# A vision tower in one kernel: bursts of two images in the middle iterations, one ring of four PSUM banks, and a reordered first iteration

## What was changed

In iterations 1 to 6 the position and score products of two images are issued together at slots 0 and 4, and the weighted values of two images together at slots 2 and 6, the second of the two in `pt_ps`. The score banks join the bank table as banks 4 and 5: in those iterations the even image's position products and the odd image's scores use them, and every other product takes the next of the four other banks in program order. `PLAN` is laid out anew for this. In the prologue and iteration 0 the loads of `b_in`, `w_o` and `w_out` are issued after the load of quad 1's rows, GpSimd's work is reordered, two idle products (`keep_streaming`) go, the first output product is made in two pieces, and a bias add moves to iteration 1.

```diff
-PRE_BANKS, POST_BANKS = (0, 1), (2, 3)
+SCORE_BANKS = (4, 5)
-LAG_SUMS, LAG_PROBS, LAG_VALUES = 1, 2, 3
+LAG_SUMS, LAG_PROBS, LAG_VALUES, LAG_PAIR = 1, 2, 3, 5
 PLAN = {
-    (0, 0): [("wo", 0)],
-    (0, 1): [("xt", 0)],
-    (1, 0): [("wo", 1), ("qk", 0), ("qk", 1)],
-    (1, 1): [("qk", 2), ("qk", 3), ("qk", 4)],
-    (1, 2): [("qk", 5)],
-    (2, 0): [("qk", 6), ("qk", 7)],
-    (2, 2): [("wo", 2), ("norm2", 0)],
-    (3, 0): [("v", 0), ("norm2", 1)],
-    (3, 2): [("v", 1)],
-    (4, 0): [("x2t", 0)],
-    (4, 1): [("v", 2), ("bias", 0)],
-    (5, 0): [("up", 0), ("up", 1)],
+    (0, 0): [("xt", 0)],
+    (0, 1): [("wo", 0)],
+    (1, 0): [("qk", 0), ("qk", 1), ("qk", 2)],
+    (1, 1): [("qk", 3), ("qk", 4)],
+    (2, 1): [("qk", 5), ("qk", 6), ("qk", 7)],
+    (2, 2): [("wo", 1)],
+    (3, 0): [("wo", 2), ("norm2", 0)],
+    (3, 1): [("v", 0)],
+    (3, 2): [("norm2", 1)],
+    (4, 0): [("v", 1)],
+    (4, 1): [("x2t", 0), ("v", 2), ("bias", 0)],
+    (4, 2): [("norm1", 0)],
+    (5, 0): [("up", 0), ("up", 1), ("norm1", 1)],
     (5, 1): [("up", 2), ("up", 3)],
     (5, 2): [("up", 4), ("up", 5)],
-    (6, 1): [("down", 0), ("norm1", 0)],
-    (7, 0): [("down", 1), ("norm1", 1)],
-    (7, 2): [("down", 2)],
+    (6, 0): [("down", 0)],
+    (6, 1): [("down", 1)],
+    (7, 1): [("down", 2)],
 }
 PLAN_FIRST = {
...
-    (5, 0): [("v", 1), ("bias", 0)],
+    (5, 0): [("v", 1)],
...
-FIRST_WO, LAST_WO = (7, 0), (7, 1)
+FIRST_WO, FIRST_REST, FIRST_BIAS, LAST_WO = (7, 0), (7, 2), (0, 1), (7, 1)
+FIRST_CHUNKS = 4
...
     if q == 0 and (slot, part) == FIRST_WO:
-        items.append(("wo", q, 0))
+        items.insert(0, ("wo", q, 0))
+    if q == 0 and (slot, part) == FIRST_REST:
+        items.append(("wo_rest", q, 0))
+    if q == 1 and (slot, part) == FIRST_BIAS:
+        items.append(("bias", q, 0))
...
+def paired(q, slot):
+    return not edge(q) and slot % 4 == 0
+def valued(q, slot):
+    return not edge(q) and slot % 4 == 2
 def probs_ahead(q, slot):
-    return slot % 2 == 0 and not edge(q) and slot != GELU_AT[q] + 1
-def rel_image(q, slot):
-    if slot % 2 or q + slot // 4 >= NQ:
-        return None
-    return q + slot // 4, (slot // 2 + 2) % G
+    return paired(q, slot)
+def rel_images(q, slot):
+    if slot % 2 or q + slot // 4 >= NQ or valued(q, slot):
+        return []
+    first = q + slot // 4, (slot // 2 + 2) % G
+    return [first, (first[0], first[1] + 1)] if paired(q, slot) else [first]
+def score_images(q, slot):
+    if slot % 2 or valued(q, slot):
+        return []
+    return [slot // 2, slot // 2 + 1] if paired(q, slot) else [slot // 2]
...
     for q, item in product_order():
-        if q in (None, 0):
+        pair = q is not None and q < NQ and not edge(q)
+        if item[0] == "scores" and not (pair and item[2] % 2 == 0):
+            ring = SCORE_BANKS
+        elif item[0] == "rel" and pair and item[2] % 2 == 0:
+            ring = SCORE_BANKS
+        else:
             ring = tuple(range(BANKS))
-        elif q >= NQ - 1:
-            ring = POST_BANKS + PRE_BANKS
-        else:
-            ring = PRE_BANKS if item[0] in ("xt", "qk", "v", "rel") else POST_BANKS
...
+            load_quad(1, 1)
+            sp.dma_start(b_in[:, :], ins["b_in"]).then_inc(ld["bin"], 16)
+            sp.dma_start(w_o[:, :, :]...).then_inc(ld["o"], 16)
+            sp.dma_start(w_out[:, :, :]...).then_inc(ld["out"], 16)
             store_band(0, 0)
...
             for q in range(NQ):
-                if q > 0:
+                if q == NQ - 1:
                     skew(q, 2)
                     skew(q, 3)
+                elif q > 0:
+                    skew(q, 2, 3)          # both stores, then both loads
...
             split(1)
+            work["norm1"](1, 1, 0)         # GpSimd
             split(2)
-            work["norm1"](1, 1, 0)
             pool.wait_ge(ld["const"], 32)
+            pool.wait_ge(ln1_step, 18)
             bias(0, 0, 0)
...
             pe.wait_ge(idle_set, 1)
-            keep_streaming(3)
+            keep_streaming(2)
...
             def iteration(q, par):         # TensorE
                 for slot in range(HALVES):
-                    if not edge(q):
-                        weighted_values(lagged(q, par, slot, LAG_VALUES))
-                    where = rel_image(q, slot)
-                    if where is not None:
-                        rel(where[0], where[0] % 2, where[1])
-                    content(lagged(q, par, slot, 0))
+                    for quad, img in rel_images(q, slot):
+                        rel(quad, quad % 2, img)
+                    for img in score_images(q, slot):
+                        content(q, par, img)
                     if edge(q):
                         weighted_values(lagged(q, par, slot, LAG_VALUES))
+                    if valued(q, slot):
+                        weighted_values(lagged(q, par, slot, LAG_PAIR))
+                        weighted_values(lagged(q, par, slot, LAG_VALUES), pt_ps)
                     if probs_ahead(q, slot):
                         probs_transpose(lagged(q, par, slot, LAG_PROBS))
                     dense(work, q, slot, 0)
                     dense(work, q, slot, 1)
+                    if valued(q, slot):
+                        pe.wait_ge(ot_evac, image(lagged(q, par, slot, LAG_VALUES))[0] + 1)
                     if not probs_ahead(q, slot):
                         probs_transpose(lagged(q, par, slot, LAG_PROBS))
                     dense(work, q, slot, 2)
...
             pe.wait_ge(p_done, 2)
-            keep_streaming(1)
             bias_bands()
...
             def iteration(q, par):         # VectorE
                 for slot in range(HALVES):
                     late_sums = slot == GELU_AT.get(q, HALVES)
+                    sums_behind = not edge(q) and slot < 2
+                    for quad, img in rel_images(q, slot):
+                        rel(quad, quad % 2, img)
+                    if paired(q, slot):
+                        for img in score_images(q, slot):
+                            scores_add(q, img)
+                    if not late_sums and not sums_behind:
+                        prob_sums(lagged(q, par, slot, LAG_SUMS))
...
```

More of the change, by code:

```diff
@@ L191, in edge @@
     return q in (0, NQ - 1)
+def paired(q, slot):
+    return not edge(q) and slot % 4 == 0
+def valued(q, slot):
+    return not edge(q) and slot % 4 == 2
 def probs_ahead(q, slot):
-    return slot % 2 == 0 and not edge(q) and slot != GELU_AT[q] + 1
-def rel_image(q, slot):
-    if slot % 2 or q + slot // 4 >= NQ:
-        return None
-    return q + slot // 4, (slot // 2 + 2) % G
+    return paired(q, slot)
[8 more added lines that the diff above has]
+    return [slot // 2, slot // 2 + 1] if paired(q, slot) else [slot // 2]
 def bank_uses(kind, q, n):
-    count = {"xt": KC, "qk": 1, "v": 2, "rel": 2, "wo": 1, "x2t": KC, "up": 1, "down": 1}.get(kind, 0)
+    count = {"xt": KC, "qk": 1, "v": 2, "rel": 2, "scores": 2, "wo": 1, "x2t": KC, "up": 1, "down": 1}.get(kind, 0)
     return [(kind, q, n, part) for part in range(count)]
@@ L218, in product_order @@
         for slot in range(HALVES):
-            where = rel_image(q, slot)
-            if where is not None:
+            for where in rel_images(q, slot):
                 yield q, ("rel", *where)
+            for img in score_images(q, slot):
+                yield q, ("scores", q, img)
             for part in range(3):
@@ L365, in build @@
         pt_ps, ot_ps = psum("pt_ps"), psum("ot_ps")
-        work_ps = [psum(f"work_ps{b}") for b in range(BANKS)]
+        work_ps = [psum(f"work_ps{b}") for b in range(BANKS)] + s_ps
         tok_ps = [work_ps[0], work_ps[1], work_ps[2], work_ps[3], s_ps[0], ot_ps]
@@ L407, in build @@
         ln2_rstd_step = sem("ln2_rstd_step")
[L408 to L412, removed]
+        work_full = [sem(f"work_full{b}") for b in range(BANKS)] + [sem("st_full0"), sem("st_full1")]
+        work_evac = [sem(f"work_evac{b}") for b in range(BANKS)] + [sem("st_evac0"), sem("st_evac1")]
         shifted_done = [sem("shifted_done0"), sem("shifted_done1")]
@@ L545, in load_band @@
                 sp.wait_ge(raw_wr[n % RAW_RING], RAW_LANDED * (n // RAW_RING + 1))
-                for half in range(2):
-                    wait(sp, st_evac[half], n - REL_RING + 1)
+                if n >= REL_RING:
+                    for half in range(2):
+                        evacuated(sp, "scores", (n - REL_RING) // G, (n - REL_RING) % G, half)
                 for a, b in R_READS:
@@ L550, in load_band, with skew @@
                                  r_skewed[n, a:b]).then_inc(rel_ld[n % REL_RING], 16)
-            def skew(q, img):
-                store_band(q, img)
-                load_band(q, img)
+            def skew(q, *images):
+                for img in images:
+                    store_band(q, img)
+                for img in images:
+                    load_band(q, img)
             def store_quad(q, tiles=range(len(TILES))):
```

(66 more changed lines are left out.)

20 lines of the change are left out of this document (9 added, 11 removed).

## The program it belongs to

```python
h = concat([cls_tok, patches8 @ W0 + b0, patches16 @ W1 + b1, patches32 @ W2 + b2], axis=1)   # 32 x 85 x 192
x = layernorm(h)
q = (x @ Wq) * K ** -0.5; k = x @ Wk; v = x @ Wv            # 8 heads, per image
content = einsum('bhtk,bhsk->bhts', q + r_w_bias, k)
r_k = positional_features(positions) @ Wrk                   # 169 relative positions
rel = relative_shift(einsum('bhtk,rhk->bhtr', q + r_r_bias, r_k))
h = h + (softmax(content + rel) @ v) @ Wo + bo
h = h + gelu(layernorm(h) @ in_weight.T) @ out_weight
```

## Where the time went without the edit

| what | value |
|---|---|
| time, median of 3 | 409.85 us |
| the profiled execution: its time, its span | 410.12 us, 408.0 us |
| TensorE (PE) matmuls busy | 390.7 us, 96% of the span |
| VectorE (DVE) busy | 259.8 us, 64% |
| ScalarE (ACT) busy | 176.5 us, 43% |
| GpSimd (POOL) busy | 91.8 us, 22% |
| chain that ended last, by engine | PE 83%, DVE 7%, issue 3%, DMA 2% |

### Its profile

One profiled execution on the slowest core, in us unless ns is written; L12 is line 12 of the kernel. 1 busy time (PEld: TensorE's weight loads), 2 busy tenths in 40 slices (PEclk: granted clock), 3 DMA queues, 4 the chain that ended last, 5 costly groups with the idle time before them and its releaser, 6 DMA issues.

```text
span 408.0 us, 15488 instructions
## 1 busy us (share of the span) xinstructions
PE 390.7 (96%) x6562; PEld 358.1 (88%) x6562; DVE 259.8 (64%) x678; ACT 176.5 (43%) x356; POOL 91.8 (22%) x125
## 2 busy tenths in 40 slices
PE   8999979979999999999999999999999998999897
PEld 4997969969989999999999898999998997898787
DVE  1126468986748675796759674967588575874521
ACT  0032536433572347433762357244733475337431
POOL 3013722321222122311312121302231131231200
PEclk9999989989999999999999999999999999999999
DMA  8967765641434243422443143414442234320000
GB/s 304 392 176 212 248 153 137 169 106 44 115 84 106 55 102 96 110 72 54 103 117 91 45 120 86 106 37 111 107 97 64 57 76 118 88 64 11 12 17 26
DMA packets 43700, 43.72 MB, mean 107 GB/s; under 512 B 27040, under 2 KB 35568, under 8 KB 43536
## 3 DMA queue, kind: packets, MB, share of 16 engines
q1 hardware_dynamic: 41312, 39.30, 37.2%
q10 hardware_dynamic: 2288, 3.41, 2.4%
q0 software_dynamic: 32, 0.02, 0.0%
HBM read 20.11 MB, written 14.27 MB: 84 GB/s over the span
## 4 chain that ended last, share of the span: by engine, by line
PE 83%; DVE 7%; issue 3%; DMA 2%; SPq 1%; ACT 1%; POOL 1%; POOLq 0%; DVEq 0%; ACTq 0%
PE work_ps L784 11%; PE work_ps L896 11%; PE work_ps L937 10%; PE work_ps L922 10%; PE work_ps L798 8%; PE work_ps L810 7%; PE ot_ps L882 7%; PE s_ps L851 5%; PE work_ps L751 5%; PE pt_ps L864 5%; DMA h_in<-h_scratch 2%; PE pt_ps L708 2%; PE work_ps L769 1%; PE work_ps L907 1%; DVE arena_r L1206 1%
## 5 line engine op out<-in xcount | busy, mean ns | idle before, releaser
L669 POOL TENSOR_TENSOR arena_p<-arena_p,precip 85x340 f32<-85x340 f32 x64 | 48.0, 750 | 221.3 <-DVE precip L1240 221.3
L1238 DVE TENSOR_REDUCE psums<-arena_p 85x4 f32<-85x340 f32 x64 | 31.5, 492 | 42.1 <-ACT arena_p L1019 41.9
L1019 ACT ACTIVATE arena_p<-shifted 85x340 f32<-85x340 f32 x64 | 30.4, 486 | 62.1 <-DVE shifted L1229 62.0
L896 PE MATMUL work_ps<-w_o,arena_o 128*114 128x192 f32 (+1 forms) x288 | 51.2, 327 | 1.3 <-ACT arena_o L1037 1.3
L937 PE MATMUL work_ps<-w_out,hid 128*114 128x192 f32 (+1 forms) x288 | 51.3, 329 | 0.1
L1206 DVE TENSOR_TENSOR arena_r<-work_ps,rel_bias 85x464 f32<-85x464 f32 x64 | 37.7, 629 | 18.7 <-PE work_ps L810 18.7
L896 PEld LDWEIGHTS work_ps<-w_o,arena_o 128*114 128x114 f32 (+1 forms) x288 | 46.0, 178 | 1.7 <-issue 1.6
L937 PEld LDWEIGHTS work_ps<-w_out,hid 128*114 128x114 f32 (+1 forms) x288 | 45.9, 178 | 1.3 <-issue 0.9
L1028 ACT COPY arena_p<-pt_ps 85x340 f32<-85x340 f32 x64 | 27.9, 435 | 43.5 <-PE pt_ps L864 43.3
L882 PE MATMUL ot_ps<-arena_p,arena_v 85*32 85x85 f32 x1536 | 35.2, 238 | 1.8 <-ACT arena_p L1028 1.8
L1229 DVE TENSOR_TENSOR shifted<-st_sb,smax 85x340 f32<-85x340 f32 x64 | 35.2, 550 | 2.2
(11 more groups left out here) (121 smaller groups left out, 750.6 us busy)
## 6 DMA issues: line engine op xcount, KB each, us to landing
r_scratch<-arena_r SPq DMA_DIRECT2D x64, 116.0 KB
arena_r<-r_scratch SPq DMA_DIRECT2D x32, 212.5 KB
arena_v<-v_tiles SPq DMA_DIRECT2D x16, 240.0 KB
arena_v<-v_tiles SPq DMA_DIRECT2D x16, 144.0 KB
r_scratch<-arena_r SPq DMA_DIRECT2D x32, 58.0 KB
out_h<-y_sb SPq DMA_DIRECT2D x16, 85.5 KB
h_scratch<-arena_p SPq DMA_DIRECT2D x14, 96.0 KB, 2.1
h_in<-h_scratch SPq DMA_DIRECT2D x14, 85.5 KB
```

The costliest lines, as they stand in the source:

```text
L669: nc.gpsimd.tensor_tensor(probn[:, buf], prob[:, buf], precip[:, buf].unsqueeze(2).to_broadcast([T, HH, T]), ALU.mult).then_inc(probn_done, 1)
L896: last = nc.tensor.matmul(bank[0:rows, 0:D], ot_sb[:, c, t0:t0 + rows], w_o[:, c, :], start=(c == 0), stop=(c == OC - 1))
```

## Measured

Slower: a run takes 3.4% more time than it did.

The changed kernel takes 422.36 us, the median of four executions (421.86 to 427.5), against 410.14 us, the median of four executions of the kernel before. The ratio is 1.0336, with a 95% interval of 1.0282 to 1.0389. The forecast was 404.0 us.

The account below looks back on a forecast made before the run. The prediction took TensorE to bound the kernel and the gain to come from the front: 2.5 + 2 + 1 us, plus 0.5 for the middle, gives 6 us off 409.85, so 404.0 us, range 399.5 to 409.5.

Parts of the forecast that it names:

- the term of 0.5 us of gain: Middle iterations: bursts save only switches between kinds of product, 0 to 2 us over six iterations, counted as 0.5 us.
- The strongest way to slower: Every burst: odd image's scores wait for VectorE, 0.5 us in twelve bursts, as much behind; about 412 us; slower 0.11.
- the gain of 6: Whole kernel: front and middle terms, 2.5 + 2 + 1 + 0.5, taken as 6 us off 409.85.
- its two waits: Front: TensorE's waits for quad 2's normalized rows (2.3 us) and the first output product's evacuation (2.1 us).
- the sum of 5.5: Front: the terms of 2.5 and 2 us for two waits and 1 us for idle products.
- The term of 2.5 us: Front: earlier row load and held-back GpSimd bias add save 2.5 of about 3.5 us at quad 2's normalized rows.
- The first wait: Front: TensorE's wait of 2.3 us for the normalized rows of the second quad.
- the terms of 2.5 and 1 us: Front: 2.5 us from quad 2's normalized rows; 1 us from one idle product fewer at start and before bias bands.
- The term of 2 us: Front: wait for first output product's evacuation and slow products behind; 2 of about 3.5 us saved, even image leaving the ring.

## Looking back

### Why the prediction was wrong

The kernel became slower because the bursts and their new plan ask for operands sooner, or make them later, than ScalarE, VectorE and the DMA queue can meet, and TensorE pauses more inside the bursts. From the start of iteration 1 to the end it takes 339.6 us in the trace instead of 322.6 (1.0 us of the difference is work moved behind that mark). With the reordered prologue and iteration 0 (the front) alone, without bursts, this part takes 323.5 us. With three orders changed in the burst kernel (the transposes of the second normalization ahead of ScalarE's table load; the position scores that iteration 1 reads back from DRAM ahead of the value moves, the transfers of the value tiles; and the value moves of iterations 2 to 6 behind the burst of slot 4), this falls to 328.0 us and the time from 422.36 to 412.03 us, ratio 1.0044 to the kernel before (0.9999 to 1.0089). So these three orders are the main cause: they bring back 11.6 of the 17.0 us in the trace. Each alone, they bring the ratio of 1.0336 to 1.0183, 1.031 and 1.0289 in this order; only the first is clear of the noise. What the bursts cost or gain without the new plan was not run.

- **"TensorE is busy 43.86 of 44 us, the products stay the same, so bursts can only save switches, 0 to 2 us."** This step failed, and with it the term of 0.5 us of gain: from iteration 1 to the end the kernel lost 16.0 us in the trace. A full TensorE tells that nothing waits now; it is no evidence that nothing will wait in a new order. The products did stay the same (390.3 us busy for 390.7), and with the three orders changed the one iteration without pauses was even shorter, 43.12 us, where a usual iteration before took 43.65. But each engine walks the new order, and the prediction looked only at TensorE's banks. The slack of each operand against its first reader had to be read, engine by engine.
- **The new plan's place for the transposes of the second normalization.** The prediction didn't look at it. In the old order ScalarE copied them and then loaded its table for the gelu (1.28 us). In the new order the table load stands ahead, and VectorE's subtraction in front of the same operand takes 2.16 us instead of 0.51 in each of iterations 1 to 6, beside a normalization and a bias add on GpSimd. TensorE waits 0.7 to 0.9 us in each of six iterations: 0.7 where the table load ended last, 0.9 where the subtraction did. With this one entry moved back the kernel took 417.98 us, ratio 1.0183 instead of 1.0336. It is the largest single cause that a run shows in the time.
- **The band of the second image.** The position scores of an image go through DRAM and come back as a band. The prediction gave these transfers no term. Two images at once need the second band some ten us sooner. In iteration 1 it was late by 3.0 us, TensorE waited 3.4 us, and the granted clock was 0.62 in the 6.5 us behind that. With the bands ahead of the value moves iteration 1 fell from 50.5 to 47.1 us in the trace; the time, 423.38 us, shows no gain.
- **Pauses inside the bursts.** TensorE stopped inside score products for 4.8 us in four pauses, against 0.9 before. The two longest come at the same place in the products in each of the six burst kernels. Without the large transfers held back they took 1.41 to 1.74 and 1.84 to 2.27 us in four traces, with them held back 1.13 and 1.29, 0.93 and 1.48 us in two. A reading that fits is that the fetch of instructions is late when 192 products follow one another, 16 to 19 ns from one to the next: one transfer of an instruction queue stands in the two us ahead of each of the two pauses, in the changed kernel and with the moves held back. Which engine it serves is not shown, and no run changed the fetch alone, so this is argued, and only the part that the large transfers add is shown.
- **"The strongest way to slower: the odd image's scores wait for VectorE to empty the banks, about 412 us."** The slower side came, and this mechanism was not the one. That wait came once, 0.8 us in iteration 1. The banks were free in time in all other bursts. The sum was also too small: 0.5 us and as much again in twelve bursts is 12 us, and with the gain of 6 taken off it gives about 416 us, not 412.
- **The front: 2.5 and 2 us for its two waits, 1 us for idle products.** In the trace the front gained 3.5 us, like for like, of the sum of 5.5, and in that of the front alone 4.3. The term of 2.5 us failed. The first wait, 2.26 us before, stayed at 2.35: the rows came earlier and VectorE began to normalize at 50.20 instead of 52.82 us, but GpSimd's weight split now ran beside it, and three operations took 3.95 us instead of 2.02.

```profile
52.82 2.02 DVE L1172 TENSOR_SCALAR xn<-h_in,ln_mv,ln_rstd 114x192 f32<-114x192 f32 x3 [1.24 <-POOL ln_rstd L654]
```

```profile
50.20 3.95 DVE L1215 TENSOR_SCALAR xn<-h_in,ln_mv,ln_rstd 114x192 f32<-114x192 f32 x3 [1.25 <-POOL ln_rstd L682]
```

  The last position product of iteration 0 starts at 73.75 us in the changed kernel and at 72.90 with the front alone, against 74.33 before, so the terms of 2.5 and 1 us gave 0.6 and 1.4 us together; with the third idle product put back it starts at 74.34, and nothing is left. The term of 2 us was too small: the wait in front of iteration 1 went whole, with its low clock, and from that last position product to iteration 1 the front gained 2.9 us in both traces. And with the front alone the time was 409.48 us, ratio 1.0004: what one trace gained, the median of ten executions did not show. Why is open in part.

A stall at the start may be part of that spread. It came in three of seven traces with two idle products, and in neither of the two traces with three; the trace of the front alone, of its fastest execution, does not have it, and no trace of its slower ones was kept. With the value moves held back the four executions took 418.62, 418.83, 423.81 and 424.02 us, and the last of them, the one with a trace, has the stall; that the other slow one has it too is not shown. VectorE makes a small operand for the bias at about 28 us, just when GpSimd begins its first weight split. The two timelines of the changed kernel, where VectorE came first:

```profile
27.35 0.29 DVE L1356 TENSOR_TENSOR bias_cols<-rr_bias,rw_bias 128x128 f32<-128x128 f32 x1 [1.98 <-DMA rw_bias<-in_rw_bias]
```

```profile
28.38 2.35 POOL L664 TENSOR_TENSOR w_lo<-arena_o,w_hi 128x1024 fp32r<-128x1024 f32 x1 [23.65 <-ACT w_hi L1130]
```

and of the kernel with the bands first, where it came second, with what TensorE did then:

```profile
27.99 2.25 DVE L1356 TENSOR_TENSOR bias_cols<-rr_bias,rw_bias 128x128 f32<-128x128 f32 x1 [3.24 <-DMA rw_bias<-in_rw_bias]
```

```profile
27.75 2.34 POOL L664 TENSOR_TENSOR w_lo<-arena_o,w_hi 128x1024 fp32r<-128x1024 f32 x1 [23.02 <-ACT w_hi L1130]
```

```profile
30.56 2.93 PE L780 MATMUL work_ps<-k_sb,arena_r 96*128 96x192 f32 x8 [2.31 <-DVE arena_p L1198]
```

VectorE's operation ends at 30.24 us, 0.15 us after GpSimd's at 30.09. TensorE has waited 2.3 us, the granted clock of 28 to 42 us is 0.58 (1.00 in the changed kernel), and iteration 1 starts at 87.45 us instead of 80.89. With two idle products GpSimd's split starts at 27.4 to 28.4 us, with three at 28.8 and 28.9. VectorE's operation, which waits for a small load, started at 27.2 to 27.7 us where it came first, and at 27.6, 28.0 and 28.3 in the three traces with the stall. So the missing product takes away 0.4 to 1.6 us of room, and whether the stall comes hangs on when the load lands. Two traces with three products are too few to show that the product prevents it.

### What to carry to other kernels

Before operations are pulled together on a full engine, list for each operand of the burst who makes it, when it is ready now, and how much sooner it is wanted; an engine without waits tells nothing about that slack. Read the order of the engines beside it too: a table load, or a wait for a transfer, that stands ahead of an operand in a queue delays all that comes behind it, and putting one piece behind it may only move the wait. When one run's trace shows a gain at the start, compare several executions before counting it, and check that the mark from which it is read has the same work ahead of it in both kernels.

### What the runs showed of the hardware

- In these traces a VectorE subtraction with both inputs in SBUF that started beside a GpSimd operation ran until that one had ended, and the profile counts this as busy time of VectorE. The subtraction of 128x128 took 0.29 us alone and 2.25, 1.90 and 2.29 us in three traces, and ended 0.15 us after GpSimd's in each; that of 85x340 took 0.51 us alone, 0.77 beside a normalization of 0.75 us, and 2.1 to 2.2 us where a bias add of 1.4 us followed the normalization. The Trainium skill, page "SBUF — State Buffer", section "SBUF: two separate sides", says that the port pair the two engines share is an exclusive lock for a whole instruction, and that the loser waits; these rows agree.
- A TensorE pause inside a run of small products, with no wait in the program, came at the same place in all six burst kernels, for the two longest, and these took 0.9 to 2.3 us. The Trainium skill, page "Runtime: NRT & Kernel Launch", section "Instruction fetch mechanics", says that instructions come in blocks of 16 KiB and that crossing a block's edge is mostly hidden. If these pauses are that, they were not hidden in the bursts.
- The clock did not fall after every such pause: behind 2.12 us it was 0.60, behind 2.24 us of another execution it stayed 1.00. Four transposes behind the first took 0.87 us, behind the second 0.53.
